# First attention on one core: a side job's six pieces, two ahead of the region's first transpose and one behind each of its four

### What is the reference?

```python
attn = jnp.einsum('bhnsd,bhnkd->bhnsk', qs * scale, key_g.reshape(B, nh, nreg, TS, hd))
k2 = TS // 8
score, index = jax.lax.top_k(attn, k2)
v_sel = vflat[bI2, hI2, nI2, index]
a_g = jax.nn.softmax(score, axis=-1)
out = jnp.einsum('bhnsk,bhnskd->bhnsd', a_g, v_sel)
...
lepe = jax.lax.conv_general_dilated(v, lepe_w, (1, 1), 'SAME', feature_group_count=C) + lepe_b[None, :, None, None]
out = out + lepe
```

### Which lines change?

In `region` of `pe_attend0` two pieces instead of three are called ahead of the first transpose, and each of the four transposes is followed by one piece, the fourth by piece 5. No instruction is added or removed on any engine, no wait changes, and the programs of the other four engines are the same.

```diff
                 if aside:
-                    for k in range(3):
+                    for k in range(2):
                         aside(k)
                 for j in range(TILES):
                     turn(r, j)
-                    if j < 3 and aside:
-                        aside(3 + j)
+                    if aside:
+                        aside(2 + j)
                     if j > 0:
                         if j == 1:
                             pe.wait_ge(*v_in[v].at(img, 64 * nth))
                         values(r, s, v, j - 1)
```

### What did one profiled run look like?

One profiled execution on the slowest core, in us unless ns is written; L12 is line 12 of the kernel. 1 busy time (PEld: TensorE's weight loads), 2 busy tenths in 40 slices (PEclk: granted clock), 3 DMA queues, 4 the chain that ended last, 5 costly groups with the idle time before them and its releaser, 6 DMA issues. The chain is left out here.

```text
span 13725.3 us, 284234 instructions
## 1 busy us (share of the span) xinstructions
PE 11371.9 (83%) x84552; PEld 7474.9 (54%) x84552; DVE 9711.3 (71%) x27618; ACT 5361.6 (39%) x14852; POOL 4730.6 (34%) x5984
## 2 busy tenths in 40 slices
PE   6889788887888878888788887889878898788978
PEld 3655446554565545655456554555545555465546
DVE  5988369783697737977379764897639885498841
ACT  3642246422463225632256222562226522265222
POOL 1235422344223442234422434224332243322532
PEclk8989889897899978999799997989978898798988
DMA  2100421004210042100422004210141101411022
GB/s 83 54 30 1 108 80 56 23 1 122 72 56 17 3 127 72 55 11 17 120 69 61 1 29 123 62 53 1 40 124 55 48 1 53 117 53 43 1 69 64
DMA packets 1113385, 746.65 MB, mean 54 GB/s; under 512 B 590450, under 2 KB 1051458, under 8 KB 1108162
## 3 DMA queue, kind: packets, MB, share of 16 engines
q1 hardware_dynamic: 1011442, 600.08, 15.9%
q0 software_dynamic: 65536, 103.01, 2.7%
q10 hardware_dynamic: 35280, 28.93, 0.6%
HBM read 522.58 MB, written 208.75 MB: 53 GB/s over the span
## 5 line engine op out<-in xcount | busy, mean ns | idle before, releaser
L1541 DVE MATCH_REPLACE8 scratch<-scratch 128x256 f32<-128x256 f32 x6272 | 2499.7, 413 | 0.0
L1537 DVE MAX8 scratch<-scratch 128x8 f32<-128x256 f32 x6272 | 2188.9, 414 | 350.0 <-ACT scratch L1128 347.1
L1755 POOL TENSOR_TENSOR scratch<-scratch 128x256 f32<-128x256 f32 x1568 | 1141.8, 728 | 3270.5 <-ACT scratch L1136 3270.5
L1699 DVE TENSOR_TENSOR scratch<-scratch,bank 128x2240 f32<-128x2240 f32 x448 | 1112.5, 2483 | 286.2 <-ACT scratch L1263 150.0
L545 POOL DMA_DIRECT2D xnp<-v_dram x2048 | 1062.3, 519 | 722.8 <-issue 347.1
L961 PE MATMUL bank<-w3s,xnp 128*120 128x256 bf16 x9072 | 1129.6, 275 | 152.6 <-ACT diag_g L1100 59.0
L961 PEld LDWEIGHTS bank<-w3s,xnp 128*120 128x120 bf16 x9072 | 985.8, 135 | 293.3 <-issue 293.3
L667 PE MATMUL bank<-mat,scratch 128*128 128x128 f32 x3136 | 711.4, 312 | 447.2 <-POOL scratch L1755 432.6
L1140 ACT ACTIVATE scratch<-bank 128x256 f32<-128x256 f32 x1568 | 596.4, 380 | 1142.1 <-PE bank L667 1091.2
L694 PE MATMUL bank<-vpad,diag 128*128 128x448 f32 x2016 | 998.6, 632 | 21.3 <-ACT att L1148 14.3
L1263 ACT ACTIVATE scratch<-bank 128x448 f32<-128x448 f32 x336 | 183.0, 545 | 1847.2 <-PE bank L832 1847.2
(11 more groups left out here) (250 smaller groups left out, 24274.7 us busy)
## 6 DMA issues: line engine op xcount, KB each, us to landing
scratch<-k_dram SPq DMA_DIRECT2D x1568, 64.0 KB, 1.9
scratch<-v_dram SPq DMA_DIRECT2D x1568, 64.0 KB, 2.1
xnp<-v_dram POOLq DMA_DIRECT2D x2048, 49.0 KB, 2.3
scratch<-k_dram SPq DMA_DIRECT2D x1024, 49.0 KB, 2.1
diag_g<-k_dram SPq DMA_DIRECT2D x1024, 49.0 KB, 2.1
scratch<-in_x SPq DMA_DIRECT2D x63, 448.0 KB, 8.0
res_dram<-att SPq DMA_DIRECT2D x16, 1568.0 KB, 6.9
q_dram<-scratch SPq DMA_DIRECT2D x56, 448.0 KB, 2.5
```

Source lines behind the costliest of these rows:

```text
L1537: dve.max(best[:, s, j, 8 * k:8 * k + 8], src[:, j]).then_inc(step, 1)
L1541: dve.match_replace(rem[:, s, j], best[:, s, j, 8 * k:8 * k + 8], src[:, j], REMOVED).then_inc(step, 1)
L1699: m = dve.tensor_tensor(prod[p], coef[p], bank[:, p, 0:A1].unsqueeze(1).to_broadcast([P, TERMS, A1]), ALU.mult)
L1755: pool.tensor_tensor(ee[:, j, :], ee[:, j, :], er[:, j, :], ALU.subtract).then_inc(kept.sem, 1)
```

### How fast was the old version?

| | |
|---|---|
| median of 3 runs | 13698.48 us (13698.0 to 13698.77) |
| the profiled execution's own time | 13726.99 us |
| its span, first to last instruction | 13725.3 us |
| busy share of the span | PE 83%, DVE 71%, ACT 39%, POOL 34% |
| TensorE clock granted, mean | 0.890 |

### What happened to the run time?

New time over old: 0.9905, so faster.

The changed kernel takes 13574.0 us (median of 4 runs, 13569.5 to 13590.26), the kernel before 13698.62 in the same session. The ratio is 0.9905, 95% interval 0.9887 to 0.9923: 124.6 us less. The profiled execution of the change takes 13569.5 us, that of before 13726.99, which is 28 us above its median; so the two traces differ by 157.5 us where the medians differ by 124.6. The interval of the ratio is 105 to 155 us.

What follows compares the result with a forecast made beforehand. DVE sets the pace of the first attention, waiting for ScalarE's score copies, late behind PE's transposes. A lap gains 0.76 + 0.76 + 1.83 = 3.35 us; five laps, eight images: 134 us off 13698.5, 13565 us, range 13545 to 13645.

Steps and rivals of the forecast that it cites:

- One product less in n = 1: Depthwise region n = 1: transposes come 0.76 us earlier, so its copies, 0.33 us late, are in time.
- One product less in n = 2: Depthwise region n = 2: one float32 product fewer ahead of its first transposes gains another 0.76 us a lap.
- no fall of the clock: PE in n = 2: piece 5 of n = 1 shortens idle time to 1.1 us, clock holds, saving 1.83 us.
- 0.9 us left of the wait: DVE at the 581.97 place: it begins at 578.62, ready at 577.72, so 0.9 us of waiting stays.
- 3.35 us a lap: Gain in each of laps 0 to 4 of the first attention: 0.76 + 0.76 + 1.83 us; lap 5 gives nothing.
- the 134 us: Whole kernel's forecast gain: five laps times eight images times 3.35 us.
- DVE's waits near 10 us an image: Sign in the profile after: DVE's waits for L1128 near 10 us an image instead of 26 to 29.
- the first rival: Clock in n = 2 falls all the same: 1.52 us a lap, 61 us in all, 13638 us; chance 0.20.
- The late last piece at nothing: Piece 5 delays PE's later work by 0.76 or 0.99 us a region; the cost was taken as 0.
- the 1.14 us to spare: Tile regions: last copy ends at 505.50, DVE starts at 506.64; even a 0.99 us delay fits inside.
- The slower rival: Delay behind piece 5 makes copies miss DVE: 0.84 us in 28 tile regions an image, 188 us, 13752 us; chance 0.04.
- Clock in the tile regions: Rival: shorter PE batches in tile regions lower the clock, 0.56 us in 224 regions, 125 us, 13690 us; chance 0.03.

Runs made afterwards that it cites:

- last_only: Kernel before with only piece 5 moved, from behind the third transposes to behind the fourth, three pieces still ahead, in every region; 13769.28 us, ratio 1.0032.
- n2_only: Kernel before with the new order in region n = 2 of each lap alone; 13696.42 us, ratio 0.9989.
- n1_only: Kernel before with the new order in region n = 1 of each lap alone; 13612.65 us, ratio 0.9925.
- nofill: Kernel before with two pieces ahead of the first transposes, pieces 4 and 5 both behind the third, none behind the fourth; 13620.63 us, ratio 0.9927.
- lepe_only: Kernel before with the new order only in the two depthwise regions, n = 1 and 2, of each lap; 13594.12 us, ratio 0.9914.
- tiles_only: Kernel before with the new order in the tile regions alone, depthwise regions in the old order; 13767.56 us, ratio 1.0042.
- tile_two_late: The change, but tile regions have three pieces ahead and pieces 4 and 5 behind the fourth transposes; 13974.63 us, ratio 1.0194 to the kernel before.
- recut: The change, with the depthwise job cut into 2, 2, 1, 1, 1, 2 products instead of 3, 2, 1, 1, 1, 1; 13539.09 us, ratio 0.9872 to the kernel before.

### Why was the prediction right, and where it wasn't?

- **One product less in n = 1, 0.76 us, and DVE's 12.19 to 11.86.** As forecast: 11.86 in laps 1 to 3, 11.99 in lap 4.
- **One product less in n = 2 and no fall of the clock, 0.76 and 1.83 us.** From the first product to the first transposes it took 4.04 us instead of 6.39, so 2.35 where I had 2.59: five products take 0.81 us each rather than 0.76. ScalarE's second wait fell from 5.58 to 3.24 us (I had 3.0), its first from 4.94 to 4.45 (I had 4.2). Idle time ahead of `values(r, 3)`: 1.16 us, forecast 1.1.
- **0.9 us left of the wait, 3.35 us a lap.** 1.00 us are left in the lap shown, 3.09 gained. Over laps 1 to 4 the mean is 3.26 us, lap 0 gives 4.2 rather than 3.35, and lap 5 0.2. So the 134 us are right in part because lap 0 gives more than its term and laps 1 to 4 less. They stand against 139.4 in the traces, and 124.6 in the medians: 13565 forecast, 13574.0 measured, DVE's waits near 10 us an image as forecast.
- **No fall of the clock came true, the reason given for it did not hold.** The prediction has the clock stay up because piece 5 of n = 1 fills the idle time, 1.1 us instead of 1.9. last_only fills it in the same way, to 1.15 us, and the clock falls in 23 of the 32 laps 1 to 4; in n2_only it holds behind 1.90 us in six. n1_only shows that n = 1's new order is enough, nofill and last_only that neither half of it is. The 1.83 us of the sum are thus right by the run, but the argument didn't earn them: that the first rival, the fall all the same, stayed out was in part luck. The Trainium skill (TensorE: Matmul & The Clock Gate, section "HAM oscillation — how this bites in real kernels") ties the fall to waits between bursts of matmuls. Its case is a longer wait, for a DMA; the prediction stretched it to a gap of 1.1 us. The traces agree in direction only: 40 laps with the fall behind gaps near 1.90 us before, none behind 1.15 in the change, but 23 behind that same 1.15 us in last_only.
- **The late last piece at nothing.** Right for this change (lepe_only is no faster), wrong as a rule: the 1.14 us to spare in the earlier trace rows don't protect n = 1 and n = 2. last_only costs 0.32%, tiles_only 0.42%. What pays for it is the piece less ahead of the next transposes, the argument that I gave against the slower rival, and that holds only where the next region's order, too, begins with two pieces.
- **The slower rival was priced too low.** I counted what a region loses beyond 1.14 us, 188 us in all. tile_two_late shows 400. The step that was too small is the 0.84 us in each tile region: regions fed by n = 5 to 7 lose up to 2.6 us, together with those of n = 4 it is 237 us, and 110 more lie behind n = 1, which I had not counted. The clock, at 1.2 GHz for 238 us in the tile regions, is part of it.
- **Clock in the tile regions.** Shorter batches of products don't lower it here: while PE works n = 3 to 7 of laps 0 to 4 the clock is at 1.2 GHz for 10 us of some 2400 in the change and for 3 us before, and no region of DVE that they feed waits. The Trainium skill (Perfetto Trace Analysis, section "Matmul Optimizations") wants matmuls back to back in batches; here the kernel with the shorter batches is 124.6 us faster, and recut, with a still shorter one in front, has the ratio 0.9872.

### What carries over to other kernels?

Where one engine's transposes feed a chain that another waits for, put the filler behind the last transpose of the group, as long as the same amount leaves the front of the next group; a late filler alone only moves the delay on. A float32 product costs twice as much after a fall of the clock (before, in n = 2, the weight loads of its rows stand 0.75 us apart at 1.2 GHz and 0.38 at 2.4), so look at the granted clock over each burst before a cut of the work is priced. Don't take a shorter idle time as proof that the clock will hold: behind the same 1.15 us it held in one order and fell in another. Test parts of a reordering together and alone: here one half gained 117 us, the other lost 56, and both gained 125.

### What did the runs show of the hardware?

DVE's small L1551 (128 x 4 float32, 0.15 us) took over 0.35 us 378 times in the thirteen traces (once before, 13 times in the change, 44 times in tiles_only). Each time it began while a `tensor_tensor` of GpSimd ran, and each time it ended 0.02 to 0.03 us behind that operation's end. Where it began less than 0.02 us behind GpSimd's start it mostly kept its own length (59 of 85). MAX8 beside a `tensor_tensor` (492.83 and 493.28 in the rows of tiles_only) takes its usual 1.40 us for four. The Trainium skill (SBUF — State Buffer, section "🔬 SBUF: two separate sides") says that VectorE and GpSimd share a port pair that one instruction holds for its whole length while the other waits, where VectorE's instruction is in a mode that uses two ports or has two inputs in SBUF. The times of L1551 agree with that; that it is in such a mode no run here shows. In the change no region that n = 3 to 8 feed is longer than 11.86 us; in tiles_only it cost the 19 us above.
